# A graph-attention and mixture-of-experts kernel: where the first dense superblock's router weights and second biases are made, and the order of the last rows' statistics

**Profiler page.** How to read it: one execution, slowest core, us unless ns; L and a number is a source line. 1 busy time by engine, 2 the same in 40 slices (tenths; PEclk the granted TensorE clock), 3 DMA queues, 4 the chain that set the end, 5 groups by cost and what they waited for, 6 DMA issues and landing times.

```text
span 799.7 us, 31111 instructions
## 1 busy us (share of the span) xinstructions
PE 718.9 (90%) x12271; PEld 696.0 (87%) x12271; DVE 651.5 (81%) x2056; ACT 635.1 (79%) x1118; POOL 258.0 (32%) x418
## 2 busy tenths in 40 slices
PE   3828899999999999999998998999979998898897
PEld 2827799999999999999988998999979998897676
DVE  6659999999999999999798999766788758465445
ACT  4639989999999999998777876888767987674543
POOL 3068220505050505050542225050374307702600
PEclk9999999999999999999999999999999999898999
DMA  9244566887878787886487333565156622773101
GB/s 262 60 138 157 162 215 211 256 252 240 253 239 252 240 252 241 254 249 173 134 289 255 105 95 90 141 189 153 40 153 195 204 70 85 213 231 114 51 14 40
DMA packets 115873, 139.30 MB, mean 174 GB/s; under 512 B 8281, under 2 KB 73361, under 8 KB 115729
## 3 DMA queue, kind: packets, MB, share of 16 engines
q1 hardware_dynamic: 100048, 118.59, 48.3%
q0 software_dynamic: 5744, 14.19, 5.9%
q10 hardware_dynamic: 9936, 4.53, 2.0%
HBM read 110.72 MB, written 26.56 MB: 172 GB/s over the span
## 4 chain that ended last, share of the span: by engine, by line
PE 44%; DVE 27%; issue 9%; ACT 7%; DVEq 4%; DMA 3%; POOL 3%; POOLq 2%; ACTq 0%; SPq 0%
PE bank L1567 26%; DVE ring L1001 8%; DVE z L982 6%; PE bank L1686 4%; PE bank L1731 3%; PE bank L1674 3%; PE bank L1716 3%; ACT ring L682 2%; DVE edges L991 2%; DVE v L968 1%; PE bank L1587 1%; PE bank L1537 1%; DMA nat<-feat_dram 1%; DMA thr_dram<-edges 1%; POOL t L531 1%
## 5 line engine op out<-in xcount | busy, mean ns | idle before, releaser
L1567 PE MATMUL bank<-v,ring 128*128 128x128 f16 x8192 | 544.5, 219 | 43.2 <-DVE ring L1001 23.2
L1567 PEld LDWEIGHTS bank<-v,ring 128*128 128x128 bf16 x8192 | 492.7, 98 | 50.2 <-issue 29.0
L682 ACT ACTIVATE ring<-edges,kpow 128x512 bf16<-128x512 int8 x512 | 348.8, 717 | 82.3 <-PE bank L1567 58.1
L1573 PE MATMUL bank<-sq,ring 128*128 128x6 bf16 x2048 | 284.2, 168 | 0.3 <-issue 0.3
L1001 DVE TENSOR_SCALAR ring<-edges,kpow 128x512 bf16<-128x512 int8 x512 | 236.2, 495 | 44.3 <-PE bank L1567 38.8
L1573 PEld LDWEIGHTS bank<-sq,ring 128*128 128x128 bf16 x2048 | 196.7, 96 | 0.0
L982 DVE TENSOR_SCALAR z<-thr,f 128x512 uint8<-128x512 f32 x256 | 116.6, 496 | 1.0
L594 POOL DMA_INDIRECT z_dram<-edges,wts x48 | 50.4, 1050 | 147.3 <-DVE wts L1293 112.3
L531 POOL TENSOR_SCALAR t<-xs,mant 128x128 f16<-128x128 f32 x24 | 21.2, 897 | 152.0 <-DVE xs L1034 152.0
L991 DVE SCALAR_TENSOR_TENSOR edges<-bank,z 128x256 uint32<-128x256 uint32 x128 | 53.7, 419 | 7.5 <-issue 0.2
L605 POOL DMA_INDIRECT edges<-y_dram,edges x48 | 51.8, 1079 | 23.3 <-issue 23.3
(11 more groups left out here) (279 smaller groups left out, 833.2 us busy)
## 6 DMA issues: line engine op xcount, KB each, us to landing
stage<-in_adj SPq DMA_DIRECT2D x43, 1024.0 KB, 5.8
nat<-in_adj SPq DMA_DIRECT2D x21, 1024.0 KB, 5.5
edges<-w_dram SPq DMA_DIRECT2D x69, 256.0 KB
z_dram<-scr SPq DMA_DIRECT2D x18, 512.0 KB, 6.7
edges<-z_dram SPq DMA_DIRECT2D x69, 64.0 KB
y_dram<-edges ACTq DMA_DIRECT2D x69, 64.0 KB, 2.0
v<-v_dram SPq DMA_DIRECT2D x12, 256.0 KB, 4.2
edges<-in_x SPq DMA_DIRECT2D x4, 512.0 KB, 5.9
```

What stands on the lines that cost most here:

```text
L682: nc.scalar.activation(by_tile(ring[:, 0, (2 * p + q) % 4, :]), by_pair(codes8[:, ds((jt + q) * N + s * W, W)]), ACT.Relu, scale=kpow[:, 0 ...
L1567: mm = nc.tensor.matmul(acc[t][:, g * F:(g + 1) * F], lhs, v[:, g, jt + q, k * F:(k + 1) * F], start=lead and g + k == 0 and t % 2 == 0, s ...
L1573: mm = nc.tensor.matmul(squares[:, o:o + 6], lhs, sq[:, jt + q, g, :], start=lead and g == 0 and t == 0, stop=False, skip_group_check=True)
```

**Timings so far.**

| | before |
|---|---|
| median of 3 executions | 804.82 us (802.12 to 805.87) |
| the profiled execution's own time | 801.69 us |
| its span | 799.7 us |
| TensorE matmul busy | 718.9 us (90%) |
| VectorE busy | 651.5 us (81%) |
| ScalarE busy | 635.1 us (79%) |
| GpSimd busy | 258.0 us (32%) |
| chain that ended last | TensorE 44%, VectorE 27%, issue 9%, ScalarE 7% |

**Computes.**

```python
def reference(x, adj, h0, a, temp, gamma, beta, Wr, br, W1, b1, W2, b2):   # x 4096 x 128, adj 4096 x 4096
    x = x + gnn(layernorm(x), h0, a, temp, adj)     # masked softmax U of leaky_relu(f1 + f2.T),
                                                    # then U @ x and U @ feat
    xn = layernorm(x) * gamma + beta
    logits = xn @ Wr + br                           # 8 experts
    top_vals, top_idx = top_k(logits, 2)
    w_full = softmax(top_vals) spread over the 8 experts      # 4096 x 8
    for e in range(8):
        h = gelu(xn @ W1[e] + b1[e])                # 128 -> 256
        y = y + (h @ W2[e] + b2[e]) * w_full[:, e]  # 256 -> 128
    return x + y
```

**Patch.** On TensorE, `weights_to_columns(6)` goes from behind the last tile round into the sums of the last superblock, behind pair 13 of 16, and `expert_biases(6)` goes ahead of the last tile round. On VectorE, `expert_biases(6)` (the copy of the transposed weights) goes from behind `combine2(7)` to a place ahead of the last tile rounds, and in the list of the dense part `norm_stats(7)` goes ahead of `add_biases(6)` and `add_expert(0, 0)`, and `norm_rows(7)` ahead of `add_expert(0, 1)`. ScalarE's list is the same as before.

```diff
@@ VectorE
                         add_routed(...)
+            expert_biases(S - 2)
             for unit in range(S * 2 * PAIRS - RING, S * 2 * PAIRS + RING):
                 tile_round(unit)
 
             layer_origin(S - 1)
             layer_features(S - 1)
             combine2(S - 1)
-            expert_biases(S - 2)
             attended(S - 1)
             add_rows(S - 1)
+            norm_stats(S - 1)
             add_biases(S - 2)
             add_expert(0, 0)
-            norm_stats(S - 1)
+            norm_rows(S - 1)
             add_expert(0, 1)
-            norm_rows(S - 1)
             add_expert(0, 2)
             norm_columns(S - 1)
@@ TensorE
                     if p == 11 and f < ROUTED:
                         ranks(f)
+                    if p == 13 and f == S - 2:
+                        weights_to_columns(f)
+            expert_biases(S - 2)
             for unit in range(S * 2 * PAIRS, S * 2 * PAIRS + RING):
                 tile_round(unit)
 
-            weights_to_columns(S - 2)
-            expert_biases(S - 2)
             hidden(0, 0)
```

**Effect.** Change in run time: -1.0%.

| | before | after |
|---|---|---|
| median | 803.47 us (4 runs, 800.53 to 805.87) | 793.77 us (4 runs, 792.28 to 795.84) |
| ratio to before | | 0.9895, 95% interval 0.9857 to 0.9932 |
| the profiled execution's own time | 801.69 us | 795.84 us |
| its span | 799.7 us | 794.0 us |
| from the end of the last sums to the end of the span | 69.5 us | 61.8 us |

The account below looks back on a forecast made before the run. TensorE's sums bound the kernel until about 730 us, then a chain passing between engines. Starting the fourth expert's products at 742.3 instead of 749.57 us saves 7.3 us, from 804.82 to 797.5 us; range 793.5 to 801.0 us.

Parts of the forecast that it names:

- the step that named the wrong engine: Behind the last sums: ScalarE's four gelus (2.9 us), loads and root (3.1 us), gelu (0.8 us) set TensorE's start near 742.3 us.
- the bias products at full clock: Ahead of the last tile: 1.15 us of TensorE work, placed where some 0.6 us was idle.
- the transposes would lengthen the sums: In the TensorE-bound sums of the last superblock: the moved transposes add 0.60 us.
- ScalarE's evacuation: Behind the last sums: starts about 1.0 us later, at 734.2 us, and ends near 735.3 us.
- The gap of TensorE behind the first hidden products: Behind the last sums: new short gaps of TensorE, about 1.3 us each.
- the fourth expert's hidden products: Dense part behind the root: TensorE starts them near 742.3 us instead of 749.57 us, 7.3 us sooner.
- The statistics: Last rows, on VectorE: ready by about 739.8 us, 0.4 us or so later than ScalarE's table needs.
- VectorE would no longer set the time: Behind the last sums: with statistics ready by about 739.8 us, VectorE no longer sets the time.
- The way to the other side: Last superblock's remaining experts: 1.3 us gaps keep half clock, seven at 3.1 us more, 819 us; slower by over 0.5%: 0.03.

**Why the prediction was right, and the step that named the wrong engine.**

The main cause: behind the last sums TensorE stood still twice in the kernel before, 2.89 us for VectorE's copy of the transposed router weights and 2.42 us for a gelu that ScalarE could only start when VectorE had made the last rows' statistics. The change takes away both waits, and with them the half clock behind the first. The stretch from the end of the last sums to the end of the span fell from 69.5 to 61.8 us, 7.7 us, at the cost of 0.44 us of transposes that now stand in the sums. That leaves 7.3 us, which was the forecast. A second profile of the changed kernel gave 61.7 us. Two comparisons of the times measured 8.4 us (5.5 to 11.5) and 6.7 us (4.6 to 8.9). The forecast time of 797.5 us was missed by more, 3.7 us (the median was 793.77 us): the executions of one kernel spread by several us.

How the 7.7 us divide is read from four kernels, by one profile of each. With TensorE products whose result nobody uses in both waits, and the order of before, the stretch was 67.0 us: 2.5 us were the half clock. With the weights and bias products moved as well (and the second wait still filled) it was 64.0 us: 3.0 us come from moving them. With the statistics moved too it is 61.8 us: the last 2.2 us. Left without filling, the weights and bias products moved alone gave a stretch of 65.6 us and a time 2.9 us below before, and the statistics alone 67.4 us and 1.8 us below. Each part alone leaves one wait, and in both profiles the clock fell behind the one that was left. The two gains sum to 6.0 us; of the 1.7 us that are missing, 1.6 us are the half clock behind the second wait in the kernel with the weights and bias products moved alone (65.6 against 64.0 us).

Point by point:

- The forecast said that the bias products at full clock would take 1.15 us and stand partly in a gap of 0.6 us. They took 1.15 us instead of 2.07 us, and ran where the last tile had waited for ScalarE, 0.60 us in the kernel before. They put off ScalarE's evacuation by 0.44 us: it started 3.39 us behind the end of the last sums instead of 2.95 us.
- It said that the transposes would lengthen the sums by 0.60 us. On the chain of waits they took 0.44 us (four at 0.11 us start to start). In the profiled execution of the changed kernel the sums ended 2.04 us later than in that of the kernel before, 1.6 us of it unrelated to the change: in the second profile of the changed kernel they ended at 729.59 us, 0.62 us earlier than before.
- It had ScalarE's evacuation start at 734.2 us. It started at 735.64 us, which is 734.0 us after taking off those 1.6 us. The gap of TensorE behind the first hidden products was forecast at about 1.3 us and was 1.29 us.
- It had the fourth expert's hidden products start near 742.3 us instead of 749.57 us. They started at 743.92 us, 742.3 us after the same subtraction.
- One step was named wrongly. The forecast let ScalarE set that start: four gelus, a table load, the root, a second load and one more gelu. Its terms, added to 735.3 us, make 742.1 us and not the 742.3 us that it wrote, and the gelu was indeed ready at 743.66 us, 742.1 us after the subtraction. But TensorE finished the second expert's sixteen products only near 743.9 us, and it was TensorE that ended last. So ScalarE's time was right, the engine that set the start was not, and that the start hit 742.3 us so exactly is partly luck.
- The statistics were forecast for 739.8 us and were there at 741.31 us, 739.7 us after the subtraction. ScalarE's root waited 0.23 us for them.
- The forecast said that VectorE would no longer set the time. It still took about 0.2 us. The kernel has TensorE wait for the bias addition ahead of the second expert's sixteen products, and the change puts that addition behind the statistics. It ended at 741.91 us, and the products' weight loads began only at 742.03 us, 0.44 us after the last ones. The six hidden products and the sixteen took 3.30 us, where such a pair takes 3.08 us elsewhere. The second profile of the changed kernel shows the same 0.44 us; with the weights and bias products moved alone, where the addition comes ahead of the statistics, the sixteen products began 1.30 us behind the start of the six and not 1.44 us. Without it TensorE would have been ready at 743.70 us, level with ScalarE.
- The way to the other side, short gaps that keep the clock low, did not come about: the granted clock was 1.00 in every window from 732 to 790 us.

Two statements of the Trainium skill can be set against the trace. The profile shows granted clocks of 0.50 (736 to 741 us before) and 1.00; the Trainium skill, page "TensorE: Matmul & The Clock Gate", section "Part 1: The HAM clock gate", says that the gate has these two levels alone, 1.2 and 2.4 GHz, and the trace agrees: in steps of half a microsecond from 732 to 751 us before, every reading is 0.50 or 1.00 but for the two in which it changed. ScalarE's two table loads took 1.28 us each, and the next instruction began 0.01 to 0.02 us behind the second. The Trainium skill, page "ScalarE: Activation LUTs", section "What ACT_TABLE_LOAD costs", has 1.28 us for the load too, and adds 1.38 us of drain for every switch; here no such drain lies on either side (gelu ends 739.82 us, load 739.84 us), so the measurement decides for 1.28 us a switch.

What stays open: with such unused products in the first wait alone the profiled execution's stretch was 66.9 us, yet the median of twelve runs was that of before (ratio 1.0007, 0.9983 to 1.0031). The clock may have fallen behind the second wait in the others; no run shows it. The price of the half clock therefore rests on the kernel before with both waits filled, 2.5 us with an interval of 0.7 to 4.3 us, and on the tails of single profiles. A price near 1 us would lie within the intervals of both kernels. That the two waits are what the change removes doesn't hang on this.

**What to carry to other kernels.**

When a stage ends and the chain of waits starts to jump between engines, list every wait of the bounding engine there and ask what each waiting item really needs. Here two items (a small copy, the last rows' statistics) stood behind work that they didn't depend on, and moving them was worth more than their own length. Ask also what now stands behind the moved item: here the bias addition did, and TensorE lost 0.2 us to it. Half clock behind a wait can cost TensorE almost as much again as the wait itself (2.5 us behind 2.89 us, 1.6 us behind 2.25 us, by single profiles), so two such waits are best removed together: by that stretch the parts alone gave 3.9 and 2.1 us, and both together 7.7 us.

**What the runs showed of the hardware.**

- A wait of 2.89 us put TensorE at 0.50: from about 734.5 to 741.3 us in the kernel before, where the clock fell during the wait (732.9 to 735.8 us), and from about 737.0 to 743.8 us in the one with the statistics moved alone, where it fell half a microsecond after the wait had ended (736.5 us). Waits of 2.2 to 2.4 us were followed by half clock in one execution (the weights and bias products moved alone, 3.33 instead of 1.95 us for sixteen products) and by full clock in two (before, and before with the first wait filled). Waits of 1.3 us were not followed by it in the four profiles that have one.
- TensorE products whose result nobody uses, put into both waits, kept the clock at 1.00 in the profiled execution, and the kernel was 2.5 us faster (0.7 to 4.3) without any work moved. Put into the first wait alone they kept it at 1.00 in the profile too, but the median was that of before.
- Executions of one kernel differed by up to 9.3 us (796.64 to 805.97 us in 29 runs of before), while the stretch behind the last sums was 61.8 and 61.7 us in the two profiles of the changed kernel. That stretch shows a change of 2 us in one profile, but it doesn't prove it for the median: with the first wait filled it was 2.6 us shorter and the median was not.
